# Two chunks of 36 slots in place of four of 18 for the sampling matrix S of pairs 1 to 3

## The diff under test

For pairs 1 to 3 S is multiplied and turned in two instructions of 36 slots each; pair 0 keeps its four chunks. A sample of 18 slots now waits for the turned chunk of 36 that holds it. In VectorE's program the turns move as well: pair 1's first chunk is turned after the hats of pair 2, its second after the reach of pair 2; for pairs 2 and 3 the first is turned after the normalisation (before, one was turned ahead of it and one after it), the second where the third and fourth were. GpSimd multiplies one chunk of 36 ahead of `power` and one behind it, in place of one and three of 18.

```diff
+        def part(k, n):
+            return slice(18 * n, 18 * n + 18) if k == 0 else slice(36 * n, 36 * n + 36)
+        def parts_turned(k, n):
+            return n + 1 if k == 0 else 4 + 2 * (k - 1) + n // 2 + 1
         def S_part(k, n):
-            s = slice(18 * n, 18 * n + 18)
+            s = part(k, n)
+            size = s.stop - s.start
...
@@ gpsimd
             mask_rows(1)
-            for n in range(4):
+            for n in range(2):
                 multiply(1, n)
...
                     multiply(k + 1, 0)
                 power(1, k - 1, k, k)
                 if ahead:
-                    for n in range(1, 4):
-                        multiply(k + 1, n)
+                    multiply(k + 1, 1)
@@ tensor, sample(k, n)
-                pe.wait_ge(ST_ready, 4 * k + n + 1)
+                pe.wait_ge(ST_ready, parts_turned(k, n))
@@ vector, turn_S(k, n)
-                    dve.wait_ge(S_pool, 4 * k + n)
-                s = slice(18 * n, 18 * n + 18)
+                    dve.wait_ge(S_pool, n if k == 0 else 3 + 2 * (k - 1) + n + 1)
+                s = part(k, n)
@@ vector
             turn_S(0, 3)
-            turn_S(1, 0)
             distances(2)
             make_hats(2)
+            turn_S(1, 0)
             measure_reach(2)
             turn_S(1, 1)
-            turn_S(1, 2)
-            turn_S(1, 3)
             residual(0)
...
                 variance(1, k - 1, k)
-                if ahead:
-                    turn_S(k + 1, 0)
                 normalise(k - 1)
...
                 if ahead:
-                    turn_S(k + 1, 1)
+                    turn_S(k + 1, 0)
...
                 if ahead:
-                    turn_S(k + 1, 2)
-                    turn_S(k + 1, 3)
+                    turn_S(k + 1, 1)
```

More of the change, by code:

```diff
@@ L238, in wait_offsets_used @@
             eng.wait_ge(reach_own, k + 1)
+        def part(k, n):
+            return slice(18 * n, 18 * n + 18) if k == 0 else slice(36 * n, 36 * n + 36)
+        def parts_turned(k, n):
+            return n + 1 if k == 0 else 4 + 2 * (k - 1) + n // 2 + 1
         def S_part(k, n):
-            s = slice(18 * n, 18 * n + 18)
+            s = part(k, n)
+            size = s.stop - s.start
             return (S[:, k, s, :].rearrange("p s (r c) -> p s r c", c=8),
-                    hat_rows(k)[:, s, :].unsqueeze(3).to_broadcast([128, 18, 4, 8]),
-                    hat_cols(k)[:, s, :].unsqueeze(2).to_broadcast([128, 18, 4, 8]))
+                    hat_rows(k)[:, s, :].unsqueeze(3).to_broadcast([128, size, 4, 8]),
+                    hat_cols(k)[:, s, :].unsqueeze(2).to_broadcast([128, size, 4, 8]))
         block = ctx.enter_context(nc.Block())
```

## What the kernel has to compute

```python
# B, C, H, W = 8, 64, 16, 16; _gn is a group norm with 32 groups of 2 channels
def _forward(x, w_off, b_off, w_conv):           # deformable 3x3 convolution
    out = conv3x3(x, w_off) + b_off               # 27 channels
    o1, o2, m = split(out, 3, axis=1)             # dy, dx and mask of the 9 taps
    py, px = ys + o1, xs + o2
    sampled = bilinear(x, py, px)                 # zero outside the image
    y = (sampled * sigmoid(m)).reshape(b, C * 9, H, W)
    return einsum('bkhw,ok->bohw', y, w_conv)

def _L1_conv_ref(x, W, b):
    xn = x / norm_over_channels(x)
    sim = relu(einsum('bcn,bcm->bnm', xn, xn)) ** 2
    t = W @ x + b
    return einsum('bnm,bcm->bcn', sim, t)

x = x + _forward(_gn(x), w_off, b_off, w_conv)
x = x + _L1_conv_ref(_gn(x), W, b)
```

## Where the time went without the edit

| | |
|---|---|
| median of 3 runs | 68.35 us |
| the profiled execution's own time | 68.62 us |
| its span | 66.9 us |
| TensorE busy, share of the span | 86% |
| VectorE busy | 67% |
| ScalarE busy | 48% |
| GpSimd busy | 43% |
| granted TensorE clock | 0.998 |
| one chunk of S on GpSimd (L289), x15 | 1225 ns mean |
| one turned chunk on VectorE (L764), x16 | 761 ns mean |
| start of the turn of pair 1's first chunk | 19.73 us, after 0.63 us idle |

### Profiler output for the unedited kernel

How to read it: one execution, slowest core, us unless ns; L and a number is a source line. 1 busy time by engine, 2 the same in 40 slices (tenths; PEclk the granted TensorE clock), 3 DMA queues, 4 the chain that set the end, 5 groups by cost and what they waited for, 6 DMA issues and landing times. The chain is left out here.

```text
span 66.9 us, 2029 instructions
## 1 busy us (share of the span) xinstructions
PE 57.3 (86%) x823; PEld 43.0 (64%) x823; DVE 45.1 (67%) x116; ACT 32.1 (48%) x58; POOL 28.7 (43%) x40
## 2 busy tenths in 40 slices
PE   3995899989999998774999998999989869789730
PEld 2763777868969964744777578777677646467400
DVE  0047637999965999999759999269952541656550
ACT  0800028787978820399507277606275090044700
POOL 6003044299699997049939149930030210030000
PEclk9999999999999999999999999999999999999999
DMA  0896000000000000000000020000020000002002
GB/s 0 238 314 219 0 0 0 10 0 0 0 10 0 0 5 0 10 0 0 0 0 0 10 78 0 10 0 0 0 82 11 0 0 0 0 0 78 0 0 78
DMA packets 1880, 1.93 MB, mean 29 GB/s; under 512 B 208, under 2 KB 1744, under 8 KB 1872
## 3 DMA queue, kind: packets, MB, share of 16 engines
q1 hardware_dynamic: 1584, 1.45, 6.7%
q10 hardware_dynamic: 288, 0.36, 1.9%
HBM read 1.29 MB, written 0.52 MB: 27 GB/s over the span
## 5 line engine op out<-in xcount | busy, mean ns | idle before, releaser
L289 POOL TENSOR_TENSOR S<-hats 128x576 f32<-128x576 f32 x15 | 18.0, 1225 | 2.2 <-DVE hats L732 1.9
L566 ACT COPY sampled<-ring 128x640 f32<-128x640 f32 x16 | 10.9, 692 | 10.4 <-PE ring L397 10.4
L277 POOL TENSOR_TENSOR rstd<-var,tab 128x1 f32<-128x1 f32 (+1 forms) x6 | 3.6, 605 | 21.2 <-DVE var L669 18.2
L397 PE MATMUL ring<-ST,xT 64*64 64x120 f32 (+1 forms) x384 | 11.9, 260 | 0.9 <-ACT sampled L566 0.6
L764 DVE STREAM_TRANSPOSE ST<-S 128x576 f32<-128x576 f32 x16 | 11.9, 761 | 0.7 <-POOL S L289 0.6
L397 PEld LDWEIGHTS ring<-ST,xT 64*64 64x64 f32 x384 | 9.1, 132 | 3.1 <-DVE ST L764 1.3
L410 PE MATMUL out_ps<-sampled,wmore_sb 128*64 128x256 f32 x80 | 9.5, 383 | 0.8 <-ACT sampled L566 0.8
L410 PEld LDWEIGHTS out_ps<-sampled,wmore_sb 128*64 128x64 f32 x80 | 5.4, 136 | 3.4 <-ACT sampled L566 1.0
L332 PE MATMUL out_ps<-warm_w 128*128 128x256 bf16 x34 | 6.3, 344 | 1.1 <-DVE warm_w L645 1.1
L587 ACT ACTIVATE sim<-sim 128x512 f32<-128x512 f32 x8 | 4.8, 627 | 4.6 <-DVE sim L800 4.5
L655 DVE BATCH_NORM_STATS2 stats<-x_sb 128x6 f32<-128x256 f32 x8 | 3.4, 422 | 3.3 <-DMA x_sb<-x 3.1
(11 more groups left out here) (88 smaller groups left out, 86.9 us busy)
## 6 DMA issues: line engine op xcount, KB each, us to landing
x_sb<-x SPq DMA_DIRECT2D x4, 128.0 KB, 3.6
out<-y_sb SPq DMA_DIRECT2D x4, 128.0 KB, 1.7
woff_sb<-woff ACTq DMA_DIRECT2D x1, 288.0 KB, 3.4
wmore_sb<-wmore SPq DMA_DIRECT2D x1, 224.0 KB, 3.6
tab<-second SPq DMA_DIRECT2D x1, 105.0 KB, 3.5
tab<-first ACTq DMA_DIRECT2D x1, 66.5 KB, 2.4
b_rows<-b_all SPq DMA_DIRECT2D x1, 64.0 KB, 3.3
```

The lines of the kernel that those rows point to most:

```text
L289: nc.gpsimd.tensor_tensor(o, a, b, ALU.mult).then_inc(S_pool, 1)
L397: mm = pe.matmul(dst[:, :, :, lo:hi], xT[64 * a:64 * a + 64, k % 2, 3 * j + m, 64 * b:64 * b + 64], st[:, 4 * h:4 * h + LOW, :, lo:hi], st ...
L566: nc.scalar.copy(dst, src).then_inc(samp_out, 1)
```

## On the chip

Run time went up by 3.2%.

The changed kernel is slower: ratio 1.0325 to the kernel before, 95% interval 1.0302 to 1.0348, which is +2.2 us on 68.35. Run once more beside other kernels it gave 1.0296 (1.0231 to 1.036). The plain medians, 68.39 us before and 71.28 us after, also hold executions some per cent longer than the rest (71.68 us before; 71.95 and 73.51 us after, at a mean granted TensorE clock of 0.976), which the ratios leave out.

The account below looks back on a forecast made before the run. The prediction took TensorE, busy nearly all the time mid-span, to pass on any delay. Late statistics and two late normalisations gave 68.35 + 0.7 + 1.1 + 0.6 = 70.75, lowered for overlap to 70.6 us, range 69.1 to 71.2.

Parts of the forecast that it names:

- a normalisation is locked out for the length of the running GpSimd instruction: Line 704 on VectorE: beside a GpSimd chunk it waits for that chunk's end, 1.25 us against 0.42 with GpSimd idle.
- the first normalisation, +1.1 us: First pass: normalisation ends 1.18 us later behind a 2.35 us chunk; about 0.1 us of slack before the reach's turn.
- the second normalisation, +0.6 us: Second pass: normalisation ends 1.18 us later; g2, ready at 41.16 and used at 41.76, has 0.6 us of slack.
- the late statistics of pair 1, +0.7 us: Pair 1: four chunks' worth turned ahead of the residual instead of three; TensorE, already waiting for statistics, waits 0.7 us more.
- what longer instructions save: GpSimd and VectorE: the fixed part of six instructions on each is saved, some tenths of a us, mostly off the path.
- The claim on idle time: TensorE, after pair 1's samples until the last pair: no idle time longer than 0.3 us, so any delay is passed on.
- The way out that did not come: VectorE's normalisation starts ahead of GpSimd's chunk, 0.42 us in both passes: 68.3 us; chances faster 0.04, within 0.3% 0.05.

## Afterwards

### Why the prediction was right, and where it was off

**The outcome and its main cause.** The change makes the kernel 3.25% slower (1.0302 to 1.0348), about 70.6 us against 68.35. The main cause is that GpSimd's multiply of the sampling matrix, started a moment ahead of VectorE's normalisation in the same pass, holds it up until it ends. A chunk of 36 slots runs 2.17 us and one of 18 runs 1.17, so each of two normalisations on the critical path took 2.25 us in place of 1.25. TensorE, which waits for what they make, gained waits of 0.74 and 0.28 us, and the stages of its program that end with the normalised pair grew by 0.90 and 0.52 us. With GpSimd's chunks in pairs 2 and 3 made longer and nothing else changed, the kernel took 70.03 and 70.06 us, some 1.6 us more than before. With the changed kernel's GpSimd waiting for the normalisation, all lengths kept, the normalisation took 0.42 us and the kernel was 0.6% slower than before instead of 3%; the one stage of its trace that stayed longer is that of pair 1, by 0.25 us. With chunks of 18 on GpSimd and the turns of 36 in their new places on VectorE it was 0.8% slower.

The Trainium skill, page "SBUF — State Buffer", section "Who interferes with whom", says of the port pair shared by VectorE and GpSimd: "Whoever issues first gets the shared pair for the whole instruction"; it counts `tensor_scalar`, the normalisation's operation, among those that can take the pair. By that rule the normalisation waits for a chunk that began before it, and the traces agree: 2.25 us behind a chunk that began 0.07 us earlier. The other order, a chunk that starts while a normalisation runs, isn't in these traces; where GpSimd was made to wait, its chunk started at 30.59, behind the end of the normalisation (30.09 + 0.42), which took 0.42 us. The block turn on VectorE isn't held up: it took 1.35 us at 25.02, beside GpSimd's chunk of 24.89 to 27.06, and 1.37 us at 32.68 with GpSimd idle.

**Right: a normalisation is locked out for the length of the running GpSimd instruction.** The prediction read it from 1.25 us against 0.42 in the kernel before, and it held when the chunk doubled.

**Size: the first normalisation, +1.1 us.** The prediction made it end 1.18 us later, with 0.1 us of slack on TensorE. The stage grew by 0.90. A chunk of 36 slots was taken as two of 18, 2.35 us; it ran 2.17, so the normalisation took 1.00 us longer and not 1.18. The slack of 0.1 us was right.

**Size: the second normalisation, +0.6 us.** The same 1.18 us were set against 0.6 us of slack. Taken with 1.00 for 1.18, that leaves 0.4; the stage grew by 0.52. Of the rest, 0.06 us lie between the end of the normalisation (43.29) and its use (43.35), which the slack had not allowed for, and about as much in TensorE's four matmuls on the first normalised pair, 0.68 us where they took 0.61 before. Those on the second took 0.71 instead of 0.61, the 0.10 us in the stage behind. That was not foreseen.

**The step that failed: the late statistics of pair 1, +0.7 us.** The prediction argued that one chunk's turn more, 0.69 us, stands ahead of the residual, so that the statistics come 0.7 us late. Measured: +0.25 us, and 0 with pair 1 multiplied and turned as before. The rows before, of VectorE, then GpSimd:

```profile
22.35 0.93 DVE L724 TENSOR_SCALAR hats<-hats 128x288 int32<-128x288 int32 x1
23.32 0.67 DVE L726 TENSOR_SCALAR hats<-hats 128x288 f32<-128x288 f32 x1
...
26.13 0.38 DVE L768 TENSOR_TENSOR x_sb<-out_ps,x_sb 128x256 f32<-128x256 f32 x1
...
18.51 4.60 POOL L289 TENSOR_TENSOR S<-hats 128x576 f32<-128x576 f32 x4 [0.18 <-ACT hats L550]
```

And GpSimd's after:

```profile
18.43 4.32 POOL L298 TENSOR_TENSOR S<-hats 128x1152 f32<-128x1152 f32 x2 [0.20 <-ACT hats L558]
```

Two things were left out. Two turns of 36 cost less than four of 18 would have, which the 0.69 us stood for: from the start of the last operation of the hats to the residual it took 3.35 us (22.95 to 26.30) against 2.81 before, with three turns of 18 (23.32 to 26.13), +0.54. The prediction had put what longer instructions save down as mostly off the path; here it is on it. And the hats ahead of them are held by GpSimd as well: its multiplies of pair 1 took 4.32 us in place of 4.60, so the operation that waits for their end took 0.65 us in place of 0.93, -0.28. With GpSimd back at 18 slots and the turns as changed it took 0.94 us, and TensorE waited 1.25 us for the statistics, 0.55 more than before the change.

**The claim on idle time.** The prediction said that TensorE has no idle time over 0.3 us between pair 1's samples and the last pair. In the kernel before there is one of 1.00 us ahead of the matmuls at 31.04, for ScalarE's copy of the samples:

```profile
31.04 0.87 PE L381 MATMUL ring<-tab,gwin 128*128 128x128 f32 x6 [1.00 <-ACT sampled L566]
```

It gave no slack: it moved with the rest to 31.20 and is 1.00 us still.

**The way out that did not come.** The prediction's strongest rival was that VectorE, idle ahead of the normalisation now, gets in before GpSimd. It started at 30.10, GpSimd's chunk at 30.03, in the old order, since GpSimd goes on from its own power instruction without a wait.

**The sum.** The terms, late statistics and two late normalisations, were 0.7 + 1.1 + 0.6 = 2.4 us, of which the forecast kept 2.25 as parts might overlap. The trace has 0.25 + 0.90 + 0.52 = 1.67 us at these places, and with 0.10 behind them and -0.08 ahead 1.69 us. The timed difference is 2.2 us, and 2.0 when both kernels were run again. So the predicted 70.6 us met the time partly by luck: the oversized terms, the first above all, stood in for 0.3 to 0.5 us that the two traces don't show. The traced execution of the kernel before, with a span of 66.9 us, seems long itself: 22 later ones that the comparisons use had 66.3 to 67.0, with a median of 66.55. Its first sample was at 14.96 us, but at 14.65 in the kernel with the long chunks alone, whose program is the same up to that point. That would explain most of it; it was not tested.

### What to carry to other kernels

Where an instruction of VectorE on the critical path is held up by GpSimd, the length of GpSimd's instruction is about its longest wait, as the 2.25 us beside 2.17 us here. Fewer and longer instructions saved GpSimd 1.0 us of its own time, and the kernel took 2.2 us more; 1.6 us of that came with the long chunks of pairs 2 and 3 alone. Before joining chunks on an engine with time to spare, look for operations elsewhere that take longer beside it than alone (1.25 us against 0.42 in this profile), and start the long instruction behind them, as the one wait more did.

### What the runs showed of the hardware that was not expected

- The held-up normalisation ended 0.15 to 0.16 us after the recorded end of GpSimd's chunk, with chunks of 1.17 and of 2.17 us, although it takes 0.42 us alone. Whether it does part of its work before, or the recorded end of GpSimd's instruction is late, wasn't tried.
- Doubling the elements took GpSimd's multiply from 1.18 to 2.175 us, so by these two about 0.19 us of each is fixed, an estimate; VectorE's block turn went from 0.77 to 1.36 us.
- TensorE's four matmuls on the normalised pair took 0.68 to 0.71 us right after a wait for VectorE and 0.61 us without one in the first two passes of the kernel before. In its last pass they took 0.69 us (at 61.35) with no wait just ahead, so the wait alone isn't shown to be the reason.
